# Two stand-alone preparations of a selective-scan decoder: new order of loads, engines and activations

### What does this kernel compute?

```python
xn = norm(x)
xz = xn @ Win
xp, z = split(xz)
u = silu(causal_depthwise_conv(xp) + conv_b)          # 4 taps
dt_r, B, C = split(u @ Wx, [64, 80])
delta = softplus(dt_r @ Wdt + bdt)
A = -exp(A_log)
h_t = exp(delta_t * A) * h_(t-1) + delta_t * u_t * B_t  # 16 states per channel
y = sum_n(h * C) + u * D
out = (y * silu(z)) @ Wblk
```

### Which lines change?

For stages 0 and 2 (`ALONE`): the queue loads the first 256 columns of the constants and the first half of X, then `early` and the convolution weights, then the rest of both; TensorE runs matmuls on zeros before and between the first matmuls of stage 0; VectorE instead of GpSimd scales stage 0's convolution weights and multiplies delta by u; the order of TensorE is x-projection, dt, then z; ScalarE copies z out unactivated and applies SiLU to it in the next stage; TensorE spreads the first two B rows over the partitions, so these two are neither read back from HBM nor copied; ScalarE makes one decay, then a second, copies z, and then makes the third.

```diff
-C_ID, C_MEAN, C_ONE, C_LT, C_HM = 0, 128, 256, 384, 448
+C_MEAN, C_CENTRE, C_ID, C_ONE, C_LT, C_HM = 0, 128, 256, 384, 512, 576
+C_FIRST = C_ID
...
+ALONE = (0, 2)
...
+PE_ALONE = ["ms", "conv0", "conv1", "xproj", "dt0", "dt1", "z0", "z1"]
+ACT_ALONE = ["square", "ln_var", "rstd", "exp_a", "neg_a", "u0", "u1", "rows", "delta0", "delta1", "kept0", "kept1"]
...
-            sp.dma_start(const[:], ins["const"]).then_inc(ld_const, 16)
-            sp.dma_start(X[:], ins["x"]).then_inc(ld_x, 16)
+            sp.dma_start(const[:, 0:C_FIRST], ins["const"][:, 0:C_FIRST]).then_inc(ld_const, 16)
+            sp.dma_start(half(X, 0), ins["x"][:, 0:HALF]).then_inc(ld_x, 16)
             sp.dma_start(early[:], ins["early"][0]).then_inc(ld_early, 16)
             load_conv(0)
+            sp.dma_start(const[:, C_FIRST:], ins["const"][:, C_FIRST:]).then_inc(ld_const1, 16)
+            sp.dma_start(half(X, 1), ins["x"][:, HALF:TOK]).then_inc(ld_x1h, 16)
...
-                sp.dma_start(BS[n % ROW_RING], stored[s % 2, n]...).then_inc(bs_ready[n % ROW_RING], 16)
+                if s not in ALONE or n >= BB_RING:
+                    sp.dma_start(BS[n % ROW_RING], stored[s % 2, n]...).then_inc(bs_ready[n % ROW_RING], 16)
...
-            def prep_alone(s, h, layer):
-                if layer == 0:
-                    centre(s, h)
-                ms(s, h)
-                for c in range(2):
-                    conv(s, h, c, layer)
-                for c in range(2):
-                    z(s, h, c)
-                xproj(s, h)
-                for c in range(2):
+            def warm(width, times):
+
+                for _ in range(times):
+                    mm(BB[0][:, 0:width], DBS[:, 0, 0:P], DBS[:, 0, 0:width], start=True, stop=True)
+
+            def u_alone(s, h):
+
+                pe.wait_ge(act_prep, act_step(s, "u1"))
+                for c in range(CH):
+                    last = mm(WK[0][0:96], early[:, E_WX + c * 96:E_WX + (c + 1) * 96], half(UZ[h], c), start=(c == 0), stop=(c == 1))
+                last.then_inc(pe_prep, 1)
+
+            def first_rows(s, h):
+
+                pe.wait_ge(act_prep, act_step(s, "rows"))
+                for n in range(BB_RING):
+                    mm(BB[n], ident[DTR:96, DTR + n:DTR + n + 1].broadcast_to([96 - DTR, P]), RW[h][DTR:96], start=True, stop=True).then_inc(b_ready, 1)
+
+            def z_alone(s, h):
+
+                for c in range(CH):
+                    mm(Y[:, c], early[:, E_WIN + 256 + c * P:E_WIN + 256 + (c + 1) * P], XN, start=True, stop=True).then_inc(pe_prep, 1)
+
+            def finish_alone(s, h):
+                u_alone(s, h)
+                for c in range(CH):
                     dt(s, h, c)
+                first_rows(s, h)
+                z_alone(s, h)
+
+            def prep_first():
+                pe.wait_ge(warm_set, 1)
+                warm(256, 3)
+                pe.wait_ge(ld_x, 16)
+                pe.wait_ge(ld_const, 16)
+                centre(0, 0)
+                warm(P, 2)
+                ms(0, 0)
+                warm(256, 5)
+                for c in range(CH):
+                    conv(0, 0, c, 0)
+                pe.wait_ge(ld_const1, 16)
+                finish_alone(0, 0)
...
+            def silu_alone(s, h):
+                for c in range(CH):
+                    act.wait_ge(pe_prep, pe_step(s, f"conv{c}"))
+                    A(half(UZ[h], c), WK[c], ACT.Silu, bias=early[:, E_CB + c:E_CB + c + 1]).then_inc(act_prep, 1)
+
+            def keep_z(s, h):
+                for c in range(CH):
+                    act.wait_ge(pe_prep, pe_step(s, f"z{c}"))
+                    A(half(UZ[h], 2 + c), Y[:, c], ACT.Identity).then_inc(act_prep, 1)
+
+            def silu_kept(s, h):
+
+                act.wait_ge(act_prep, act_step(s, "kept1"))
+                z = UZ[h][:, 2 * HALF:4 * HALF]
+                A(z, z, ACT.Silu).then_inc(z_done, 1)
...
                 if lead:
-                    for n in range(EXP_AHEAD):
-                        decay(s, n, h)
-                    copy_b(s, 0)
-                    copy_b(s, 1)
+                    decay(s, 0, h)
+                    decay(s, 1, h)
+                    keep_z(s, h)
+                    decay(s, 2, h)
...
-                conv_copy(2)
-                silu(2, 0, alone=True)
+                silu_alone(2, 0)
...
+            def scale_conv_alone(layer):
+                vec.wait_ge(ld_early, 16 * layer + 16)
+                vec.wait_ge(ld_conv, 16 * layer + 16)
+                win = early[:, E_WIN:E_WIN + CH * P].unsqueeze(1).broadcast_to([P, TAPS, CH * P])
+                V.tensor_tensor(wconv[:], wconv[:], win, ALU.mult).then_inc(wconv_ready, 1)
...
+            def du_alone(s, h):
+                for c in range(CH):
+                    vec.wait_ge(act_prep, act_step(s, f"delta{c}"))
+                    last = V.tensor_tensor(DU[h][:, c], DL[h][:, c], half(UZ[h], c), ALU.mult)
+                last.then_inc(du_ready, 1)
...
             vec.wait_ge(setup_done, 2)
-            prep_alone(0, 0, 0)
+            scale_conv_alone(0)
+            xn(0, 0, 0)
+            du_alone(0, 0)
...
+            G_.memset(DBS[:, 0], 0.0).then_inc(warm_set, 1)
             G_.memset(first_tokens, 0.0).then_inc(setup_done, 1)
             G_.memset(eps_col[:], EPS).then_inc(setup_done, 1)
-            scale_conv(0)
-            delta_u(0)
             scan(0)
...
-            delta_u(2)
             scan(2)
```

More of the change, by code:

```diff
@@ L85 @@
 L_COLS = 512
-C_ID, C_MEAN, C_ONE, C_LT, C_HM = 0, 128, 256, 384, 448
+C_MEAN, C_CENTRE, C_ID, C_ONE, C_LT, C_HM = 0, 128, 256, 384, 512, 576
+C_FIRST = C_ID
 C_NEG = C_HM + 16
-C_CENTRE = C_NEG + 1
-C_TRI = C_CENTRE + P
+C_TRI = C_NEG + 1
 C_EXP = C_TRI + P
@@ L122, with __init__ @@
 XA_VEC = {"resid": 2, "scale1": 9, "sum0": 16, "scale0": 22}
+ALONE = (0, 2)
 class Steps:
-    def __init__(self, first, rest):
-        self.first, self.rest = first, rest
+    def __init__(self, usual, alone=None, first=()):
+        self.names = [list(first if s < 2 else ()) + (alone if alone and s in ALONE else usual) for s in range(STAGES)]
     def __call__(self, s, name):
-        if s < 2:
-            return s * len(self.first) + self.first.index(name) + 1
-        return 2 * len(self.first) + (s - 2) * len(self.rest) + self.rest.index(name) + 1
+        return sum(len(names) for names in self.names[:s]) + self.names[s].index(name) + 1
 PE_PREP = ["ms", "conv0", "conv1", "z0", "z1", "xproj", "dt0", "dt1"]
+PE_ALONE = ["ms", "conv0", "conv1", "xproj", "dt0", "dt1", "z0", "z1"]
 ACT_PREP = ["square", "ln_var", "rstd", "exp_a", "neg_a", "conv0", "u1", "u0", "z0", "z1",
             "rows", "delta0", "delta1"]
+ACT_ALONE = ["square", "ln_var", "rstd", "exp_a", "neg_a", "u0", "u1", "rows", "delta0", "delta1", "kept0", "kept1"]
 VEC_PREP = ["xn"]
 VEC_FIN = ["gated0", "gated1", "resid"]
[L142 to L145, removed]
+pe_step = Steps(PE_PREP, PE_ALONE, ["centre"])
+act_step = Steps(ACT_PREP, ACT_ALONE)
+vec_step = Steps(VEC_PREP, first=["xn0"])
+fin_step = Steps(VEC_FIN)
 def decoder(nc, ins, out):
@@ L295, in decoder @@
         WK = [bank[:, 6], bank[:, 7]]
+        ld_x1h, ld_const1, warm_set = sem("ld_x1h"), sem("ld_const1"), sem("warm_set")
         ld_x, ld_const, ld_sel, ld_gate = sem("ld_x"), sem("ld_const"), sem("ld_sel"), sem("ld_gate")
@@ L307, in decoder @@
         dbu_ready, scan_done, g_ready, ysum_done = sem("dbu_ready"), sem("scan_done"), sem("g_ready"), sem("ysum_done")
-        dbs_ready = sem("dbs_ready")
+        dbs_ready, z_done = sem("dbs_ready"), sem("z_done")
         pe_out, vec_fin, du_ready = sem("pe_out"), sem("vec_fin"), sem("du_ready")
@@ L349, in row_loads, with b_loads @@
             return 16 * (T(s, n) // ROW_RING + 1)
+        def b_loads(s, n):
+            skipped = sum(a <= s for a in ALONE) if n % ROW_RING < BB_RING else 0
+            return row_loads(s, n) - 16 * skipped
         stored = nc.dram_tensor("stored_rows", (2, BCROWS, HALF), F32, kind="Internal").ap()
@@ L404, in spread_rows @@
                         sp.wait_ge(b_ready, VB_(j // NST, j % NST) + 1)
-                sp.dma_start(BS[n % ROW_RING], stored[s % 2, n].unsqueeze(0).broadcast_to([P, HALF])).then_inc(bs_ready[n % ROW_RING], 16)
+                if s not in ALONE or n >= BB_RING:
+                    sp.dma_start(BS[n % ROW_RING], stored[s % 2, n].unsqueeze(0).broadcast_to([P, HALF])).then_inc(bs_ready[n % ROW_RING], 16)
                 wait(sp, g_ready, T(s, n) - ROW_RING + 1)
@@ L449, in centre @@
                     pe.wait_ge(act_prep, act_step(s - 1, "delta1"))
+                    pe.wait_ge(ld_x1h, 16)
                 mm(WK[0], centre_w, half(X, h), start=True, stop=True).then_inc(pe_prep, 1)
@@ L484, in skip @@
             def skip(s, h, layer):
-                if s not in (0, 2):
+                if s in ALONE:
+                    pe.wait_ge(act_prep, act_step(s, "kept1"))
+                else:
```

(32 more changed lines are left out.)

### Where does the old version spend its time?

One profiled execution on the slowest core, in us unless ns is written; L12 is line 12 of the kernel. 1 busy time (PEld: TensorE's weight loads), 2 busy tenths in 40 slices (PEclk: granted clock), 3 DMA queues, 4 the chain that ended last, 5 costly groups with the idle time before them and its releaser, 6 DMA issues.

```text
span 986.8 us, 7949 instructions
## 1 busy us (share of the span) xinstructions
PE 833.5 (84%) x2330; PEld 369.7 (37%) x2330; DVE 671.8 (68%) x818; ACT 560.9 (57%) x892; POOL 487.1 (49%) x215
## 2 busy tenths in 40 slices
PE   6488769997999497998979797897978779799997
PEld 2133223444673142333323242333333237444442
DVE  0599996433401789989998999999989746342212
ACT  3787461001235787776878687677866634344444
POOL 1587763000000688978798887988788600000000
PEclk9799879997999798998999899899979999799999
DMA  6455330500000455554545455444454320000000
GB/s 229 141 171 178 112 116 25 206 1 11 1 1 3 165 186 172 161 144 148 177 165 161 151 181 174 158 152 160 142 159 128 109 116 2 1 1 0 1 0 21
DMA packets 52266, 106.77 MB, mean 108 GB/s; under 512 B 6432, under 2 KB 6560, under 8 KB 51456
## 3 DMA queue, kind: packets, MB, share of 16 engines
q1 hardware_dynamic: 51648, 104.23, 32.3%
q10 hardware_dynamic: 576, 2.04, 0.5%
HBM read 105.07 MB, written 1.18 MB: 108 GB/s over the span
## 4 chain that ended last, share of the span: by engine, by line
PE 36%; issue 18%; POOL 16%; DVE 15%; ACT 10%; DMA 4%; SPq 0%; POOLq 0%; DVEq 0%; ACTq 0%
DVE arena L1246 8%; POOL KE_mid L1551 7%; PE bank L789 6%; POOL arena L1551 6%; PE bank L811 6%; DVE bank L1239 3%; PE bank L631 3%; DMA ffw<-stored_rows 3%; PE bank L626 3%; ACT ffw L957 2%; POOL DBS L1558 2%; PE bank L673 2%; PE bank L465 2%; PE bank L847 2%; PE bank L720 1%
## 5 line engine op out<-in xcount | busy, mean ns | idle before, releaser
L1246 DVE TENSOR_TENSOR_SCAN arena<-ffw,bank 128x512 f32<-128x512 f32 x320 | 370.5, 1201 | 22.7 <-ACT bank L974 19.6
L1551 POOL TENSOR_TENSOR arena<-arena,ffw 128x1024 f32<-128x1024 f32 x80 | 188.2, 2359 | 71.9 <-DVE arena L1246 71.7
L957 ACT ACTIVATE ffw<-arena,negA 128x504 f32<-128x504 f32 x320 | 206.9, 702 | 22.5 <-DVE arena L1246 22.3
L1551 POOL TENSOR_TENSOR KE_mid<-arena,ffw 128x1024 f32<-128x1024 f32 x80 | 188.2, 2364 | 43.3 <-DVE arena L1246 43.1
L1239 DVE TENSOR_TENSOR bank<-arena,bank 128x512 f32<-128x512 f32 x260 | 164.9, 679 | 35.3 <-ACT bank L967 35.3
L495 PE MATMUL bank<-KE_mid,const 128*128 128x512 f32 x320 | 155.0, 623 | 26.9 <-POOL KE_mid L1551 26.9
L495 PE MATMUL bank<-arena,const 128*128 128x512 f32 x320 | 159.6, 642 | 21.4 <-POOL arena L1551 21.3
L967 ACT ACTIVATE bank<-ffw 128x512 f32<-128x512 f32 x130 | 76.9, 592 | 74.5 <-DVE bank L1239 37.8
L495 PEld LDWEIGHTS bank<-arena,const 128*128 128x128 f32 x320 | 64.2, 206 | 112.6 <-issue 74.0
L495 PEld LDWEIGHTS bank<-KE_mid,const 128*128 128x128 f32 x320 | 59.8, 196 | 118.1 <-issue 64.1
L465 PE MATMUL bank<-arena,wconv 128*128 128x512 f32 (+3 forms) x160 | 71.5, 599 | 9.9 <-DVE arena L1230 5.0
(11 more groups left out here) (189 smaller groups left out, 966.7 us busy)
## 6 DMA issues: line engine op xcount, KB each, us to landing
ffw<-stored_rows SPq DMA_DIRECT2D x320, 256.0 KB, 3.6
ffw<-in_w SPq DMA_DIRECT2D x4, 2048.0 KB, 11.5
wconv<-in_conv_w SPq DMA_DIRECT2D x5, 512.0 KB, 4.9
late<-in_late SPq DMA_DIRECT2D x10, 256.0 KB, 4.0
early<-in_early ACTq DMA_DIRECT2D x4, 499.0 KB, 5.7
pio<-in_pin SPq DMA_DIRECT2D x1, 1024.0 KB, 10.2
pio<-in_pout SPq DMA_DIRECT2D x1, 1024.0 KB, 12.0
stored_rows<-rows SPq DMA_DIRECT2D x10, 64.0 KB, 2.9
```

Source lines behind the costliest of these rows:

```text
L957: last = A(o, d, ACT.Exp, scale=negA[h][:, c * NST + n:c * NST + n + 1])
L1246: V.tensor_tensor_scan(H[n % H_RING][:, c], DA[:, n % DA_RING, c], DBU[:, c], 0.0, ALU.mult, ALU.add).then_inc(scan_done, 1)
L1551: G_.tensor_tensor(G[n % G_RING], H[n % H_RING], CS[n % ROW_RING].unsqueeze(1).broadcast_to([P, CH, HALF]), ALU.mult).then_inc(g_ready, 1)
```

### How long did it take before?

| what | value |
|---|---|
| median of 3 runs | 990.9 us (988.42 to 991.39) |
| profiled execution, its time / its span | 988.62 us / 986.8 us |
| busy share PE, DVE, ACT, POOL | 84%, 68%, 57%, 49% |
| one exponential of the decay, 128x504 (ACT) | 702 ns |
| one scan 128x512 / one B multiply 128x512 (DVE) | 1201 ns / 679 ns |
| one copy of a B row into PSUM (ACT) | 592 ns |
| loads at the start: const and X issued at / X used at | 0.74 and 1.18 us / 5.25 us |
| first conv matmul, stage 0 / stage 2 | 13.05 us / 306.26 us |
| first scan instruction, stage 0 / stage 2 | 35.85 us / 328.29 us |

### What happened to the run time?

The kernel now needs 1.6% less time.

| what | before | after |
|---|---|---|
| median of 4 runs each | 991.12 us (988.42 to 991.39) | 974.66 us (972.91 to 976.02) |
| ratio, 95% interval | | 0.9839 (0.9815 to 0.9863) |
| profiled span | 986.8 us | 971.9 us |

A forecast was written before the change was run, and what follows sets the result against it. Scans are bound by VectorE, so the starts of the first scans of stages 0 and 2 count: 9.6 and 5.1 us, 14.7 of 990.9 us, less 0.7 us for new gaps, gives 977 us, range 972 to 983.

The forecast's parts named there:

- X earlier: Stage 0 start: X lands at 5.2 us behind the whole constants table; loading half of X sooner takes 1.0 us off.
- Centring and variance product at full speed: Stage 0: each took 2.09 us as one slow matmul; keeping TensorE busy takes 1.5 us off the two.
- Convolution: Stage 0: 8.90 us, its first half at twice the time per matmul; keeping TensorE busy takes 1.9 us off.
- Weights of the convolution kept from binding: Stage 0: the reduced load queue and VectorE's scaling keep the convolution's weights from binding; no size given.
- No gate SiLUs between convolution and x-projection: Stage 0: without gate SiLUs between these two steps, 1.1 us less.
- The tail: Second softplus to first scan, stage 0: of 6.8 us one table load and two exponentials remain, 4.1 us less.
- Sum: All savings ahead of the first scan of stage 0 together: 9.6 us.
- Stage 2: Same stretch loses 4.2 us, postponed SiLUs about 0.9, together 5.1 us; warming gives nothing as matmuls ran before.
- the work added on ScalarE hides: Copies of z, wide SiLU, two decays beside first scans: ScalarE needs some 1.9 us per state against VectorE's 3.6.
- unnamed gaps: Allowance of 0.7 us for new gaps, set against the 14.7 us of savings.
- what is won at the first scans moves everything behind it unchanged: Stages 0 and 2: an earlier first scan should move everything behind it; stages between don't change in form.
- The feared other side: Stages 0 to 9: rings of rows and decays run dry, 2 us each, 20 us, near 996 us; slower: 0.03.

### Why was the prediction right?

The forecast was 977 us, in a range of 972 to 983, with faster at 0.92; 974.66 us was measured. The main cause of the gain is the shorter stretch between the last softplus and the first scan of stages 0 and 2. It fell from 6.76 to 2.66 us and from 6.83 to 2.66 us, 8.3 us in all, and the kernel before with this part of the change alone took 0.9897 of its time (0.987 to 0.9923), 10.2 of the 16.0 us gained. Three things make the tail shorter: the copies of B rows no longer stand behind three decays on ScalarE (2.33 and 1.88 us in the two stages), TensorE spreads the rows instead of a copy (1.77 and 2.29 us), and VectorE instead of GpSimd multiplies delta by u (1.1 and 1.2 us once the copy is gone, nothing while it is there; contained in the other two).

Step by step, for the stretch up to the first scan of stage 0:

- X earlier: forecast 1.0 us, measured 0.63. This is one trace of each. X is first used at 4.11 to 4.65 us in the five kernels with the new loads and at 5.06 to 5.25 us in the three with the old.
- Centring and variance product at full speed: forecast 1.5, measured 1.47. Three other kernels with the same start took 2.25, 2.61 and 3.19 us for the two where the changed one took 2.67 by the same measure, so the close hit is in part luck. Convolution: forecast 1.9, measured 1.94. Without the matmuls on zeros, all else as changed, they took 2.08, 2.08 and 9.25 us and the first scan came 3.49 us later. The Trainium skill, "TensorE: Matmul & The Clock Gate", section "What's actually happening", has the array at 1.2 GHz when idle and at 2.4 GHz once busy; the trace agrees in the durations, 1.04 us per matmul entry of the variance product without the matmuls on zeros and 0.56 us with them.
- Weights of the convolution kept from binding, at no cost in the sum: only just. VectorE's scaling ran from 8.33 us, when they had landed, and the norm followed at 9.47 us without idle time. With delta*u on GpSimd, where the norm's input was ready at 8.94 us, the norm waited for the scaling until 9.30 us.
- No gate SiLUs between convolution and x-projection: forecast 1.1, measured 0.96 (from the end of the convolution to the end of softplus 7.14 us before, 6.18 after).
- The tail, from the end of the second softplus to the first scan: forecast 4.1, measured 4.10. ScalarE's table load and the two exponentials of one decay are what remains, 1.28 and 1.3 us back to back. The Trainium skill, "ScalarE: Activation LUTs", section "What ACT_TABLE_LOAD costs", gives 1283 ns for the load, as here, and 1380 ns more for a drain, which does not show: the load starts 0.01 us after softplus ends and the exponential 0.02 us after the load ends.
- Sum: forecast 9.6, measured 9.16.

Stage 2: forecast 4.2 for the tail and 0.9 for the SiLUs, measured 4.17 and 1.00.

Two steps failed. The first: that the work added on ScalarE hides, because it needs 1.9 us per state against VectorE's 3.6. The average was right and the place was not. The postponed SiLU (1.05 us, 128x1024) fell into the densest stretch of stage 0, ahead of copies that VectorE waits for at state 11, and its wait grew from 2.12 to 3.06 us. The changed kernel and all five variants of it postpone the SiLU and lost 0.94 to 0.96 us there; the kernel before with the new tail alone does not, and lost nothing. In stage 2 it cost about as much: VectorE waited 3.36 us at state 11 in the changed kernel and 2.27 us in the kernel before with the new tail alone. By this reckoning postponing the SiLUs gave 0.96 and 1.00 us ahead of the first scans and took 0.94 and 1.09 us behind them, nothing on balance. A kernel with only this SiLU moved was not run. The 2.0 us lost are more than the 0.7 us allowed for unnamed gaps. That 974.66 us still lies below the forecast is luck: a growth of the lead that was not in the sum made up for it.

The second: the forecast held that what is won at the first scans moves everything behind it unchanged. The lead over the kernel before grows from 13.32 us at the first scan of stage 2 to 14.95 us at that of stage 9, and with the new tail alone from 7.15 to 9.94 us. In between it moves up and down by up to 1.1 us at a time, and two of these steps can be read. In stage 4 the changed kernel gains 1.1 us and in stage 5 it loses 1.1 us, at the same place, the output projection. The windows there (us, busy time of each engine, PEclk, DMA share, GB/s); first before, in stage 4:

```profile
448.00:456.00 8.00, 7.92 (x12) 3.47 (x13) 6.99 (x9) 4.23 (x8) 6.95 (x4) 0.63 0.36 129
```

and after, the same work in stage 4, then that of stage 5:

```profile
435.00:442.00 7.00, 6.51 (x11) 2.79 (x12) 7.00 (x9) 3.40 (x6) 5.95 (x4) 0.76 0.33 113
...
490.00:497.00 7.00, 5.75 (x7) 2.52 (x8) 6.85 (x8) 2.82 (x6) 7.00 (x4) 0.52 0.32 120
```

TensorE's granted clock was 0.63 before and 0.76 after in stage 4, and 0.52 after in stage 5, mixtures of its two levels of 1.2 and 2.4 GHz; in the 8 us ahead of the first two windows TensorE was busy for 56% of the time before and 44% after. The output projection took 3.00 us and VectorE waited 1.01 us for it before in stage 4 and, almost to the hundredth, after in stage 5 (2.99 and 1.00 us). The other kernel had 1.89 and 1.88 us at these two places and no wait. Which matmuls meet the lower clock differs from kernel to kernel and from execution to execution: the 12 runs of the kernel before in one series lie between 985.05 and 992.97 us, at mean granted clocks from 0.928 to 0.942. All seven other kernels end up with some growth against the one trace of the kernel before, 0.57 to 2.79 us. So the last 2 us of the gain are not shown to be the change's own. The rest of the growth was not traced.

The feared other side, rings that run dry because only one decay is ready when the scan starts, did not come: the second and third scans of stage 0 follow at the same distance, 3.42 us, as before.

### What carries over to other kernels?

Where a pipeline starts or restarts, list what its first step needs and put nothing else ahead of it on any engine: two of six exponentials sufficed for the first scan, and the other four, with the copy of the first B row behind them, cost about 2 us in each of two places. Then look which operand binds next, since a cheaper engine for one of them (here delta*u) is worth nothing while another is late and 1.1 us once it is not. Work that is postponed needs a place looked up in the timeline; the idle share of an engine over the stage says nothing about the stretch into which the work falls. Here it cost 0.94 and 1.09 us, as much as it had saved.

### What did the runs show of the hardware?

- Matmuls on zeros from 1.31 us on, 2.93 us long, brought the convolution at 10.7 to 12.8 us to 6.95 us in five kernels; it took 8.90 to 9.25 us in three kernels without them. The product on X right behind them took 2.07, 1.12, 1.55, 1.49 and 2.08 us after idle times of 0, 0.30, 0.38, 0.41 and 0.82 us. At that point the full speed (1.02 us) had come in some executions and not in others, and the idle time does not tell which. These are single traces.
- A table load of ScalarE took 1.28 us, with 0.02 us before it and 0.01 us behind it, in each of the eight traces around the softplus of stage 0.
- In the first 17 us of the kernel before, the granted clock stands at 1.00 in the windows although the matmuls take the double time (2.07 us for a product that takes 1.02 us at full speed). At the start of this kernel the speed is read from durations, not from that column.
- With the B rows through HBM, a row was there earlier than expected: its store was issued at 21.30 us, its load at 22.96 us, and it was ready by 26.63 us.
